# Two graph layers with a symmetric sweep: fewer VectorE steps in sweep 2, two row copies on ScalarE, and first loads in halves

**Profiler page.** How to read it: one execution, slowest core, us unless ns; L and a number is a source line. 1 busy time by engine, 2 the same in 40 slices (tenths; PEclk the granted TensorE clock), 3 DMA queues, 4 the chain that set the end, 5 groups by cost and what they waited for, 6 DMA issues and landing times.

```text
span 602.0 us, 7453 instructions
## 1 busy us (share of the span) xinstructions
PE 589.5 (98%) x2710; PEld 486.0 (81%) x2710; DVE 507.5 (84%) x825; ACT 297.4 (49%) x402; POOL 10.9 (2%) x21
## 2 busy tenths in 40 slices
PE   8999999999999999999999999999999999999994
PEld 4787788888888888888888888888888877888893
DVE  5999999989898969896968696787587965999997
ACT  6644543643363255324532363225454255778885
POOL 0000040000000000000000000000000000000001
PEclk9999999999999999999999999999999999999997
DMA  8966863544455435532542353334474555899962
GB/s 302 342 237 220 268 213 105 193 157 141 140 175 172 134 106 182 160 120 88 192 141 87 124 175 114 129 109 136 142 244 163 188 183 201 287 398 348 331 227 88
DMA packets 32996, 112.29 MB, mean 187 GB/s; under 512 B 3968, under 2 KB 4864, under 8 KB 32960
## 3 DMA queue, kind: packets, MB, share of 16 engines
q1 hardware_dynamic: 32112, 109.73, 53.7%
q0 software_dynamic: 560, 1.84, 0.8%
q10 hardware_dynamic: 288, 0.26, 0.2%
HBM read 109.71 MB, written 2.10 MB: 186 GB/s over the span
## 4 chain that ended last, share of the span: by engine, by line
PE 81%; DVE 11%; issue 3%; DMA 2%; SPq 1%; ACT 1%; DVEq 0%
PE sum L905 20%; PE sum L906 20%; PE sum L907 20%; PE ah L905 4%; PE ah L907 4%; PE ah L906 4%; DVE x_lo L551 4%; PE mix L945 2%; DVE a_lo L551 2%; PE mlp L936 2%; PE mlp L927 1%; PE mlp L926 1%; PE mlp L929 1%; DMA part<-x 1%; DMA raw<-adj 1%
## 5 line engine op out<-in xcount | busy, mean ns | idle before, releaser
L391 ACT ACTIVATE a_hi<-raw 128x1024 fp32r<-128x1024 f32 x155 | 163.3, 1061 | 204.9 <-PE ah L907 135.1
L551 DVE TENSOR_TENSOR a_lo<-raw,a_hi 128x1024 fp32r<-128x1024 f32 x155 | 188.8, 1222 | 58.8 <-ACT a_hi L391 58.1
L905 PE MATMUL sum<-a_hi,x_hi 128*128 128x512 f32 x512 | 202.1, 395 | 2.1 <-DVE a_lo L551 2.0
L907 PE MATMUL sum<-a_hi,x_lo 128*128 128x512 f32 x512 | 199.3, 389 | 0.0
L906 PE MATMUL sum<-a_lo,x_hi 128*128 128x512 f32 x512 | 199.3, 389 | 0.0
L568 DVE TENSOR_TENSOR rowacc<-rowacc,raw 128x1024 f32<-128x1024 f32 x120 | 146.4, 1220 | 0.1
L905 PEld LDWEIGHTS sum<-a_hi,x_hi 128*128 128x128 f32 x512 | 96.2, 188 | 24.6 <-issue 4.4
L907 PEld LDWEIGHTS sum<-a_hi,x_lo 128*128 128x128 f32 x512 | 96.1, 188 | 20.2
L906 PEld LDWEIGHTS sum<-a_lo,x_hi 128*128 128x128 f32 x512 | 96.2, 188 | 19.9 <-issue 0.7
L551 DVE TENSOR_TENSOR x_lo<-raw,x_hi 128x1024 fp32r<-128x1024 f32 x44 | 52.4, 1216 | 5.2 <-ACT x_hi L391 5.2
L391 ACT ACTIVATE x_hi<-raw 128x1024 fp32r<-128x1024 f32 x44 | 44.8, 1056 | 12.1 <-PE ah L907 6.7
(11 more groups left out here) (121 smaller groups left out, 562.5 us busy)
## 6 DMA issues: line engine op xcount, KB each, us to landing
raw<-adj SPq DMA_DIRECT2D x199, 512.0 KB, 3.4
res<-x SPq DMA_DIRECT2D x7, 256.0 KB, 5.6
part<-x SPq DMA_DIRECT2D x7, 256.0 KB, 7.3
out<-res POOLq DMA_DIRECT2D x7, 256.0 KB, 2.3
wts<-weights SPq DMA_DIRECT2D x1, 576.0 KB, 5.0
raw<-adj SPq DMA_DIRECT2D x2, 256.0 KB, 3.5
out<-res SPq DMA_DIRECT2D x2, 128.0 KB, 1.7
res<-x ACTq DMA_DIRECT2D x1, 128.0 KB, 3.4
```

The lines of the kernel that those rows point to most:

```text
L391: nc.scalar.activation(hi[:, c], slot(n), ACT.Copy).then_inc(s_hi, 1)
L551: nc.vector.tensor_tensor(lo[:, c], slot(n), hi[:, c].bitcast(F32), ALU.subtract).then_inc(s_lo, 1)
L905: nc.tensor.matmul(acc[:, :], w_hi[:, wc], hi[:, ac], start=first, stop=False)
L907: return nc.tensor.matmul(acc[:, :], w_lo[:, wc], hi[:, ac], start=False, stop=last)
```

**Timings so far.**

- time, median of 3 runs: 603.96 us (603.40 to 605.44)
- the profiled execution, its own time: 603.75 us
- span of the profiled execution: 602.0 us
- TensorE busy: 589.5 us, 98%
- VectorE busy: 507.5 us, 84%
- ScalarE busy: 297.4 us, 49%
- granted TensorE clock, mean: 0.994

**Reference program.**

```python
def _cxin_conv(x, a, eps, W, b):            # L = 3 layers, D = 128, N = 4096
    ax = a @ x
    h = ax + (1.0 + eps[0]) * ax
    for i in range(L):
        h = jax.nn.relu(h @ W[i].T + b[i])
    return h
out1, out2 = _cxin_conv(x, adj, eps1, W1, b1), _cxin_conv(x2, adj, eps2, W2, b2)
x = layernorm(x + jnp.concatenate((out1, out2), axis=1) @ Wm.T + bm)

d_inv_sqrt = jnp.sum(adj, axis=1) ** (-0.5)
A_norm = d_inv_sqrt[:, None] * adj * d_inv_sqrt[None, :]
x = layernorm(x + jax.nn.relu(A_norm @ x @ W))   # layernorm: eps 1e-5, over the 128 columns
```

**Change tried.** The layernorm's square root now reads the variance itself, with the epsilon as ScalarE's bias, so the VectorE step that wrote variance + epsilon is gone (its sum is redone inside the correction step, which had the same number of steps before). The degree's root is written straight into its place, without a copy. Row blocks 0 and 7 now lie whole in a PSUM bank of their own at the end (block 7 stays in the bank in which the turns began it), and ScalarE copies them out where VectorE copied one and added the other. The banks of the other rows are dealt out anew. The bias addition of the last block moves from sweep 2 into the last turn. All places (`LAGS`, `TAIL_LAGS`) are new. At the start units 0 and 1 are loaded in halves ahead of any x on SyncE's queue, and the first x blocks come whole on ScalarE's queue; the row sums of the first turn lag a little more.

```diff
-AH2 = {0: 0, 1: 1, 2: 2, 3: 0, 7: 1, 5: 1, 6: 0, 4: 2}
+AH2 = {0: 0, 1: 1, 2: 2, 3: 0, 7: 3, 5: 1, 6: 0, 4: 2}
...
-STEP_NAMES = ("aggregate", "out", "relu", "add", "stats", "moments", "value", "sqrt", "recip", "square", "fix", "rstd",
-              "shift", "norm")
+STEP_NAMES = ("aggregate", "out", "relu", "add", "stats", "moments", "sqrt", "recip", "square", "fix", "rstd", "shift",
+              "norm")
 LAGS = [
-    (3, 2, 8, 9, 10, 11, 12, 14, 15, 15, 16, 18, 19, 21),
-    (4, 3, 9, 10, 11, 12, 13, 15, 15, 16, 18, 18, 19, 21),
-    (4, 3, 8, 8, 9, 10, 11, 13, 14, 15, 18, 19, 19, 23),
-    (4, 4, 8, 9, 10, 11, 14, 16, 17, 18, 19, 22, 22, 24),
-    (4, 4, 9, 11, 12, 13, 14, 15, 15, 16, 17, 18, 19, 21),
-    (4, 4, 8, 12, 13, 13, 16, 18, 19, 21, 21, 21, 22, 24),
-    (4, 4, 9, 11, 13, 15, 15, 16, 17, 17, 20, 20, 23, 23),
-    (1, 1, 6, 8, 12, 13, 11, 12, 13, 16, 18, 18, 21, 22),
+    (7, 2, 11, 12, 13, 14, 15, 15, 16, 17, 19, 20, 21),
+    (7, 2, 11, 12, 12, 13, 14, 14, 14, 18, 20, 21, 22),
+    (7, 2, 11, 12, 13, 14, 15, 15, 16, 17, 19, 20, 21),
+    (7, 2, 11, 12, 13, 14, 15, 15, 16, 17, 18, 19, 20),
+    (7, 2, 11, 12, 13, 14, 15, 15, 16, 17, 18, 19, 20),
+    (4, 2, 8, 9, 10, 11, 12, 12, 13, 14, 15, 16, 17),
+    (4, 2, 8, 9, 10, 11, 12, 12, 13, 14, 15, 16, 17),
+    (1, 1, 6, 8, 12, 13, 12, 13, 16, 18, 18, 21, 22),
 ]
...
 TAIL_NAMES = ("aggregate", "relu", "add", "stats", "sqrt", "root", "norm")
 TAIL_LAGS = [
-    (6, 9, 13, 14, 13, 15, 16),
-    (13, 13, 15, 20, 21, 22, 22),
+    (4, 6, 10, 14, 15, 17, 18),
+    (7, 6, 14, 14, 17, 18, 18),
 ]
...
+WHOLE = (0, NB - 1)
...
-ROWACC_LAG = {k: min(4, 1 + k // 4) if k < UPB else max(0, 4 - (k - UPB) // 2) for k in range(N1)}
+TURN0_LAG = (1, 1, 2, 3, 3, 3, 3, 3, 3, 3, 3, 3, 4, 4, 4, 4)
+ROWACC_LAG = {k: TURN0_LAG[k] if k < UPB else max(0, 4 - (k - UPB) // 2) for k in range(N1)}
...
-        ah2_bank = [sum_bank[0][0], ah_bank, sum_bank[1][0]]
+        ah2_bank = [sum_bank[0][0], sum_bank[1][0], mlp_bank[0], ah_bank]
...
-            for h in range(2):
-                sp.dma_start(raw[:, h * BLOCK:(h + 1) * BLOCK], adj[0][:, h * BLOCK:(h + 1) * BLOCK])\
-                  .then_inc(s_a0[h], 16)
-            sp.dma_start(piece(res, 0, 1), x1[0][:, HALF:]).then_inc(s_x0[0][1], 16)
-            sp.dma_start(piece(part, 0, 1), x2[0][:, HALF:]).then_inc(s_x0[1][1], 16)
...
-                sp.dma_start(slot(n), adj[source]).then_inc(s_raw[n % RAW_SLOTS], 16)
+                if n < FIRST:
+                    for h in range(2):
+                        c = slice(h * BLOCK, (h + 1) * BLOCK)
+                        sp.dma_start(slot(n)[:, c], adj[source][:, c]).then_inc(s_a0[n][h], 16)
+                else:
+                    sp.dma_start(slot(n), adj[source]).then_inc(s_raw[n % RAW_SLOTS], 16)
...
-            act.dma_start(piece(res, 0, 0), x1[0][:, :HALF]).then_inc(s_x0[0][0], 16)
-            act.dma_start(piece(part, 0, 0), x2[0][:, :HALF]).then_inc(s_x0[1][0], 16)
+            act.dma_start(cols(res, 0), x1[0]).then_inc(s_x0[0], 16)
+            act.dma_start(cols(part, 0), x2[0]).then_inc(s_x0[1], 16)
...
+            def deviation(q, moments, count):
+                act.wait_ge(moments, count)
+                nc.scalar.activation(root[q][:, JT:2 * JT], meanvar[q][:, 1:2 * JT:2], ACT.Sqrt,
+                                     bias=eps_all[:, :]).then_inc(s_sqrt[q], 1)
+
+            def copy_aggregate(p, i):
+                act.wait_ge(s_used, NA + LAST[p] + 1)
+                if p >= 2:
+                    act.wait_ge(s_z, p - 1)
+                nc.scalar.activation(hid[p % 2][:, :], ah2_bank[AH2[i]][:, :], ACT.Copy).then_inc(s_copied, 1)
...
-            def variance(s, base, q=0):
-                dve.wait_ge(s, base + 3)
-                nc.vector.tensor_scalar(value[q], meanvar[q][:, 1:2 * JT:2], LN_EPS, None, ALU.add)\
-                  .then_inc(s_root[q], 1)
...
             def out_product(p):
-                pe.wait_ge(s_agg, p + 1)
+                pe.wait_ge(*aggregated(ROWS2[p]))
```

**After the run.** Slower: a run takes 0.53% more time than it did.

The changed kernel took 607.77 us (median; single executions 605.5 to 608.9), the kernel before 603.81 us beside it: a ratio of 1.0053, 95% interval 1.0033 to 1.0074. One execution of each, 853.77 and 856.55 us, lies far above the others and is left out of the ratio and the range. The kernel is slower, by 4.0 us in the medians and by 3.2 us in the ratio, where 600.5 us was forecast. The traced execution is the longest of them, 608.86 us, so its trace holds 5.1 us (span 607.1 against 602.0) where the medians differ by 4.0.

A forecast was written before the change was run, and what follows sets the result against it. TensorE was taken as hardly waiting from about 13 us to the last row's products, VectorE as second full engine in sweep 2, gains lying before and behind: 603.96 - 1.2 (start) - 2.3 (end) = 600.5 us, range 598.3 to 602.6.

The forecast's parts named there:

- The start, counted as 1.2 us won: Start: unit 1, loaded in halves before any x, comes while unit 0 is multiplied, ending TensorE's 1.46 us wait; 1.2 us won.
- 3.5 us less VectorE work before the tail: Sweep 2: variance steps, a copy and additions removed or moved earlier, right half's addition put first; about 3.5 us less VectorE work.
- The freed steps in mid-sweep buy nothing while TensorE is full there: Mid-sweep 2: freed VectorE steps and ScalarE's two copies buy nothing by themselves while TensorE is full.
- The tail, 2.3 us: End: the right half's addition comes sooner after the last big product; 2.3 us won of a 2.6 us delay.
- a delay of 2.6: End: the delay to be won before VectorE adds the right half, 594.12 less 591.52 us.
- the two corrections of 0.3 us: Tail: two steps fewer in two chains give 0.3 us; the left half's later correction and store take about 0.3 back.
- The slower case that was named: Sweep 2: VectorE, needing five units' lead over TensorE, lags by three; 3.7 us lost, 606.5 us; slower overall 0.07.

**Why the prediction was wrong.**

The forecast was 600.5 us, faster by 3.5; measured were 607.8 us, slower by 4.0. The main cause of the slower time is the longer lag of the first turn's row sums. With the old lag put back and nothing else, the changed kernel took 605.35 in place of 607.77 us (1.0008 of the kernel before, against 1.0053), and the new lag alone, put into the kernel before, made it slower from 603.90 to 605.56 us.

The forecast gain was lost by a second cause, the new order of steps in sweep 2. It makes that stretch 90.4 us long where it was 84.7, and gives only 2.0 us of it back in the tail. With the old lag the stretch took 88.7 us, and with all old places of the seven rows as well 84.5 us again; but then the tail grew to 12.8 us, and the time stayed at 605.24 us. So neither order brought the gain.

- **The start, counted as 1.2 us won: missed.** What was reasoned about happened: unit 1 came while unit 0 was multiplied, the wait of 1.46 us went, and unit 2's products began 0.9 us earlier than before. But the sum left out that the row sums of the first turn were to lag more. A load slot is free only after its row sum, so a pair of loads that had been issued at 15.71 us was issued at 20.46 us, TensorE stood again at 21.7 and 48.3 us, and the last merge of the two branches came at 507.9 us in place of 506.5. In the traces of six kernels with the halves and the old lag it comes at 505.8 to 507.1 us, mostly 505.8: the halves by themselves win some 0.7 us at best, not 1.2. The Trainium skill's "Perfetto Trace Analysis", section "DMA Optimizations", says that splitting a DMA may let some of its chunks start sooner; this trace agrees in so far as unit 1's products began at 9.17 in place of 10.40 us, but its loads were also moved ahead of the x blocks, and no run separates the two.
- **"3.5 us less VectorE work before the tail": missed.** From the last merge to the end VectorE's busy time fell by 2.2 us only, from 89.9 to 87.7; the bias addition that was counted in the 3.5 us had stood at 495.5 us, ahead of this stretch. Up to the last low part the busy time stayed at 79.2 us (79.05 before), since the new places brought steps of rows 5 and 6 forward from the tail. Only with the old places does the saving show there: 76.7 us.
- **"The freed steps in mid-sweep buy nothing while TensorE is full there": the wrong picture.** VectorE was busy 79.05 of 81.06 us in that stretch. TensorE is full only as long as VectorE stays ahead of it, so the order of VectorE's and ScalarE's steps is part of the path. In the new order VectorE idles 7.3 us in place of 2.0, and TensorE stands. 5.6 us of that are waits for ScalarE, which in its turn waits 10.6 us for VectorE's variances where it had waited 6.1. In the other five traced kernels with the roots in their new places these waits of ScalarE are 10.6 to 11.8 us; with the old places of the first five rows they are 7.7 us and the stretch 86.6, with all old places 2.6 us and 84.5. They go with the slow stretch; that they make it slow is not shown, as the root's place was not changed alone.
- **The tail, 2.3 us: near.** It won 2.0 us (8.8 in place of 10.8), by putting the right half's addition behind the last product. The 2.3 were taken out of a delay of 2.6 without a term of their own, as the two corrections of 0.3 us cancel. And the gain was bought with steps moved into the full stretch: with the old row-sum lags in all, the new places gave 88.7 us for sweep 2 and 8.8 for the tail, the old places 84.5 and 12.8, and the first five rows' old places alone 86.6 and 10.5. The sums are 97.5, 97.3 and 97.1, against 95.5 before: time changed sides, and the times (605.4, 605.2 and 605.2 us) hardly differ.
- **The slower case that was named happened, and is not the whole cause.** In sweep 2 a row block's sum is taken out of PSUM seven units behind its last product, its output product stands two behind, and so VectorE must be five units ahead of TensorE; the case was that it would not be. TensorE waited 2.75 us for row 1's sum, where 3.7 had been estimated from a lag of three units. The granted clock then fell to 0.50, the 1.2 GHz level, which cost about 3.0 us more and which the sum did not hold. That the 606.5 us named for this case lies near the 607.8 measured is in part luck: it held neither the clock nor the late loads, and left out the tail's gain. And taking the wait away alone, by later products (607.49 us) or by an earlier sum of row 1 (607.41 us), moved the median by nothing that can be told: TensorE then waited for rows 5 and 6, for row 7's copy, or for low parts.

What stays open: executions of one kernel differ by up to 3 us, and one of each was traced. The ten with the old row-sum lags fall into two groups, three at 603.2 to 603.6 us and seven at 605.3 to 605.9; the traced one is of the slower group, and what separates them is not known. So the split of the 4.0 us over the two causes is good to about a microsecond, and the row at which TensorE stands in the other executions is not known. Sweep 2 and tail together hold 1.6 to 2.0 us more than before in all three splits above, and what makes that is not shown. A kernel with the old places and a tail ordered for them was not tried, nor one with ScalarE's roots alone put further behind the variances.

**What to carry to other kernels.**

Where two engines are nearly full in the same stretch, count the work of the second up to its last product for the first: steps saved there are worth something only if nothing from the tail moves into their place. Count its idle time too, and look for two engines that wait for each other in turn. With engines that keep strictly to their order, a wait taken away at one row came back at another here. Whatever holds a load slot longer (here a row sum that was put off) is a change of the loads, and belongs in the sum. When several variants trade one stretch against another at a constant total, look for what is common to them before tuning places further.

**What the runs showed of the hardware.**

The clock's answer to a short stand was not the same each time. Behind 2.75 us of waiting TensorE had 0.50 of its clock for some 6 us. With the old row-sum lags and a wait of 1.87 us at the same row it fell as well, for about 3 us; behind a wait of 1.92 us, some 10 us later in the kernel with row 1's sum moved, it stayed at 1.00, as it did behind a wait of 1.79 us with later output products:

```profile
547.00:548.00 1.00, 1.00 (x7) 0.50 0.95 303
548.00:549.00 1.00, 1.00 (x5) 0.50 0.98 344
549.00:550.00 1.00, 1.00 (x4) 0.63 0.99 299
```

```profile
556.00:558.00 2.00, 1.19 (x9) 1.00 1.00 391
```

(Length, TensorE's busy time, granted clock, DMA; the first is the kernel with the old row-sum lags, the second the one with row 1's sum moved.) So a wait of nearly two microseconds was followed by some 3 us at half the clock in one trace and by none in two others. The Trainium skill, "TensorE: Matmul & The Clock Gate", section "Part 1: The HAM clock gate", says that the lower level is the default and that activity releases it; the 0.50 behind 2.75 us of standing agrees, and the 1.00 behind 1.92 us shows that a shorter stand need not bring it.
